# Scores in eight tiles over four banks, output projection by 128x128 products, width transform beside q and k

**Profile.** How to read it: one execution, slowest core, us unless ns; L and a number is a source line. 1 busy time by engine, 2 the same in 40 slices (tenths; PEclk the granted TensorE clock), 3 DMA queues, 4 the chain that set the end, 5 groups by cost and what they waited for, 6 DMA issues and landing times. The chain is left out here.

```text
span 2898.9 us, 147349 instructions; the slowest of 8 cores (2867.0 to 2898.9 us)
## 1 busy us (share of the span) xinstructions
PE 2764.8 (95%) x64006; PEld 2057.9 (71%) x64006; DVE 2141.3 (74%) x2871; ACT 1969.3 (68%) x5092; POOL 1463.6 (50%) x2052
## 2 busy tenths in 40 slices
PE   8997999999999999999999999999999999988875
PEld 1116787877777877788777777877777877867532
DVE  8985777777778777788777777777777877860443
ACT  5655777777777777777777777777777777760200
POOL 0003555666666666666666666666666666650000
PEclk8888889999999999999999999999999999995655
DMA  9992212111111111111122222222222222117499
GB/s 304 338 321 100 79 64 79 64 64 64 64 64 64 64 64 64 64 64 64 64 78 93 93 93 93 93 93 92 93 93 92 93 92 92 49 52 261 156 329 327
DMA packets 68440, 331.09 MB, mean 114 GB/s; under 512 B 26132, under 2 KB 27028, under 8 KB 31448
## 3 DMA queue, kind: packets, MB, share of 16 engines
q1 hardware_dynamic: 67800, 321.66, 31.9%
HBM read 254.26 MB, written 67.37 MB: 111 GB/s over the span
## 5 line engine op out<-in xcount | busy, mean ns | idle before, releaser
L825 POOL TENSOR_SCALAR k_heads<-k_sb,head_mask 128x256 f32<-128x256 f32 x1024 | 477.0, 478 | 906.8 <-ACT k_sb L685 906.8
L650 ACT ACTIVATE probs<-turn_bank 128x512 f32<-128x512 f32 x1024 | 557.2, 595 | 199.9 <-PE turn_bank L545 187.7
L737 DVE TENSOR_REDUCE peak<-score_banks 128x16 f32<-128x1024 f32 x512 | 622.4, 1216 | 24.9 <-PE score_banks L529 24.1
L741 DVE TENSOR_TENSOR shifted<-score_banks,peak 128x1024 f32<-128x1024 f32 x512 | 626.9, 1224 | 17.5
L529 PEld LDWEIGHTS score_banks<-k_heads,q_sb 32*64 32x64 f32 x16384 | 448.9, 133 | 195.9 <-issue 194.8
L529 PE MATMUL score_banks<-k_heads,q_sb 32*64 32x128 f32 x16384 | 576.6, 276 | 6.0 <-DVE shifted L741 3.2
L676 ACT ACTIVATE v_diag<-yv_bank 64x128 f32<-64x128 f32 x2048 | 554.3, 271 | 26.4 <-PE yv_bank L514 8.4
L545 PE MATMUL turn_bank<-ident,shifted 128*128 128x128 f32 x4096 | 564.9, 281 | 0.0
L545 PEld LDWEIGHTS turn_bank<-ident,shifted 128*128 128x128 f32 x4096 | 442.7, 141 | 89.3 <-issue 89.2
L780 DVE TENSOR_TENSOR xs<-qk_banks,xs 128x256 f32<-128x256 f32 x512 | 217.4, 425 | 314.4 <-ACT k_sb L685 271.8
L859 POOL TENSOR_TENSOR shared<-shared,mod_cur 128x512 f32<-128x512 f32 x256 | 325.4, 1272 | 231.5 <-DVE sum_sq L805 231.5
(11 more groups left out here) (120 smaller groups left out, 2572.8 us busy)
## 6 DMA issues: line engine op xcount, KB each, us to landing
p_x<-in_x SPq DMA_DIRECT2D x64, 1024.0 KB, 7.1
shared<-in_x_t SPq DMA_DIRECT2D x64, 1024.0 KB, 5.0
xs<-in_x SPq DMA_DIRECT2D x64, 1024.0 KB, 5.1
x<-xs SPq DMA_DIRECT2D x28, 1024.0 KB, 4.4
shared<-x SPq DMA_DIRECT2D x16, 1024.0 KB, 17.1
out<-xs SPq DMA_DIRECT2D x16, 1024.0 KB, 18.4
out<-shared SPq DMA_DIRECT2D x16, 1024.0 KB, 18.6
xs<-x SPq DMA_DIRECT2D x12, 1024.0 KB, 16.5
```

The lines of the kernel that those rows point to most:

```text
L650: nc.scalar.activation(probs[:, t % 2, UP * u:UP * u + UP].rearrange("p a g h n -> p (a g h n)"), turn_bank[u][:], ACT.Exp)\
L737: nc.vector.tensor_reduce(peak[:, t % 2, :], rows, axis=AX.X, op=ALU.max).then_inc(peak_ok, 1)
L741: nc.vector.tensor_tensor(shifted[:, t % 2].rearrange("p g w h n -> p (g w h) n"), rows, peak[:, t % 2, :].unsqueeze(2).to_broadcast([P, C ...
L825: last = nc.gpsimd.tensor_scalar(k_heads[:, c % 4, :, :, h, :].rearrange("p o w n -> p (o w) n"), k_sb[:, c % 2].rearrange("p o w n -> p ( ...
```

**Starting point.**

- median of 3 runs: 2883.62 us (2883.14 to 2885.16)
- the profiled execution: its time, its span: 2900.72 us, 2898.9 us (slowest of 8 cores; fastest 2867.0)
- busy in the span: PE, weight loads: 2764.8 us (95%), 2057.9 us (71%)
- busy: DVE, ACT, POOL: 2141.3 (74%), 1969.3 (68%), 1463.6 us (50%)
- mean granted TensorE clock of that core: 0.928
- DVE maximum, subtraction: mean of one: 1216 ns, 1224 ns, 512 of each
- ACT copies of V: mean of one: 271 ns, 2048 of them

**Task.**

```python
def _L0_conv_ref(vid, ...):            # attention in patches of 8x8 pixels, 4 heads of 16
    x = vid.reshape(t, nh, PS, nw, PS, c).transpose(0, 1, 3, 2, 4, 5).reshape(t * nh * nw, PS * PS, c)
    qkv = jnp.einsum('bnc,dc->bnd', x + modulator[None], w_qkv) + b_qkv
    q, k, v = jnp.split(qkv, 3, axis=-1)            # each to (B, heads, 64, 16); q * scale
    attn = jax.nn.softmax(jnp.einsum('bhnd,bhmd->bhnm', q, k), axis=-1)
    out = jnp.einsum('bhnm,bhmd->bhnd', attn, v)    # back to (B, 64, 64)
    return jnp.einsum('bnc,dc->bnd', out, w_proj) + b_proj   # back to the image

def _L1_conv_ref(x, W_real, W_imag):   # 32 x 17 Fourier modes of the image, mixed over channels
    spec = rfftn(x); ...; conv_modes = jnp.einsum('bimn,mnio->bomn', xs, Wc); ...; return irfftn(conv)

x = x + _L0_conv_ref(_gn(x), ...)      # x: (4, 512, 512, 64), float32
x = x + _L1_conv_ref(_gn(x), ...)
```

**Patch.** The scores of one step go to four banks, 256 columns of each, and alternate windows go to the other half of the partitions, so that eight tiles of 32x64 of the array are used where four were. The turn has no banks of its own; it writes over the first two score banks. The output projection is two products of 128x128 with the whole block matrix where it was eight of 64x64. The width transform writes beside q and k instead of beside V. q and k are moved together by ScalarE, with one bias, the rest of k's bias is added where GpSimd masks it, and VectorE's move of q is gone. The maximum and subtraction go in two halves, values and sums come one step later, and the order of the calls in each tick is changed.

```diff
-        qk_banks, score_banks = bank("qk_banks", 2), bank("score_banks", 2)
-        turn_bank = [bank(f"turn_bank{i}") for i in range(2)]
-        value_bank, yv_bank = bank("value_bank"), bank("yv_bank")
+        qk_banks, score_banks = bank("qk_banks", 2), bank("score_banks", 4)
+        value_bank, v_bank = bank("value_bank"), bank("v_bank")
...
             def scores(s, t):
                 wait_item(pe, kh_ok, s, -1, NC, t + 1)
-                wait_item(pe, q_ok, s, -1, NC, t + 1)
-                wait_item(pe, shift_ok, s, -1, NC, t)
-                for pair in range(CH):
-                    for half in range(2):
-                        for g in range(2):
-                            rows = slice(64 * half + 32 * g, 64 * half + 32 * g + 32)
-                            o = 512 * g + P * pair
-                            last = nc.tensor.matmul(score_banks[64 * half:64 * half + 64, o:o + P],
-                                                    q_sb[rows, t % 4, pair % 2, pair // 2, :],
-                                                    k_heads[rows, t % 4, pair % 2, pair // 2].rearrange("p h n -> p (h n)"),
-                                                    start=True, stop=True)
+                wait_item(pe, qk_ok, s, -1, NC, t + 1)
+                wait_item(pe, shift_ok, s, -1, 2 * NC, 2 * t)
+                wait_item(pe, probs_ok, s, -1, NU, UN * (t - 1))
+                for twin in range(UP):
+                    for odd in range(2):
+                        for half in range(2):
+                            for g in range(2):
+                                rows = slice(64 * half + 32 * g, 64 * half + 32 * g + 32)
+                                to, o = 64 * (half ^ odd), 512 * (2 * half + g) + P * twin
+                                last = nc.tensor.matmul(score_banks[to:to + 64, o:o + P],
+                                                        qk_sb[rows, t % 4, odd, 0, twin, :],
+                                                        k_heads[rows, t % 4, odd, twin].rearrange("p h n -> p (h n)"),
+                                                        start=True, stop=True)
             def turn(s, t):
-                wait_item(pe, shift_ok, s, -1, NC, t + 1)
+                wait_item(pe, shift_ok, s, -1, 2 * NC, 2 * t + (3 if live(s, -1, t + 1) else 2))
                 for u in range(UN):
                     wait_item(pe, probs_ok, s, -1, NU, UN * t + u - 1)
-                            o = (2 * j + g) * P
-                            last = nc.tensor.transpose(turn_bank[u][:, o:o + P],
-                                                       shifted[:, t % 2, g, UP * u + j].rearrange("p h n -> p (h n)"),
+                            o = 512 * u + (2 * twin + g) * P
+                            last = nc.tensor.transpose(score_banks[:, o:o + P],
+                                                       shifted[:, t % 2, u, g, twin].rearrange("p h n -> p (h n)"),
...
             def project_out(s, c):
                 for i in range(2):
                     tok = heads[:, (s + off) % 2, 2 * r + i].rearrange("p w j -> p (w j)")
-                    for side in range(2):
-                        for half in range(2):
-                            rows, to = slice(64 * half, 64 * half + 64), slice(64 * side, 64 * side + 64)
-                            o = 512 * (half ^ side) + 3 * P + C * i
-                            last = nc.tensor.matmul(qk_banks[to, o:o + C], tok[rows, to], w_out[rows, rows],
-                                                    start=True, stop=True)
+                    last = nc.tensor.matmul(qk_banks[:, 512 * i + 3 * P:512 * i + 4 * P], tok, w_out[:], start=True, stop=True)
...
             def tick(s, c):                      # TensorE
                 scores(s, c - 2)
+                if c in (3, 7) and live(s, -3):
+                    wait_item(pe, y_ok, s, -3, 2, c // 4 + 1)
+                project_out(s, c)
+                project_v(s, c)
+                project_qk(s, c)
+                if c in (2, 6):
+                    width_transform(s, c // 4)
                 turn(s, c - 3)
-                project_v(s, c)
-                project_out(s, c)
-                project_qk(s, c)
-                values(s, c - 3)
-                if c in (0, 4):
-                    width_transform(s, c // 4)
+                values(s, c - 4)
...
-            def move_k(s, t):                    # ScalarE
+            def move_qk(s, t):
-                wait_item(act, q_ok, s, -1, NC, t + 1)
-                wait_item(act, kh_ok, s, -1, NC, t - 1)
-                nc.scalar.activation(k_sb[:, t % 2].rearrange("p o w n -> p o (w n)"), halves(P, 2 * P), ACT.Identity,
-                                     bias=b_in[:, 1:2]).then_inc(k_ok, 1)
+                wait_item(act, qk_ps, s, -1, NC, t + 1)
+                if t in (2, 6) and live(s, -3):
+                    wait_item(act, y_ps, s, -3, 2, t // 4 + 1)
+                wait_item(act, kh_ok, s, -1, NC, t - 3)
+                wait_item(act, score_ps, s, -1, NC, t - 3)
+                nc.scalar.activation(qk_sb[:, t % 4].rearrange("p o i w n -> p o (i w n)"), halves(0, 2 * P), ACT.Identity,
+                                     bias=b_q[:, 0:1]).then_inc(qk_ok, 1)
...
             def tick(s, c):                      # ScalarE
+                move_qk(s, c)
+                if c in (2, 6):
+                    move_modes(s, c // 4)
+                exponentials(s, c - 3)
+                spread_v(s, c)
+                inverse_sums(s, c - 4)
                 if c % 2 == 1:
                     square(s, c)
-                exponentials(s, c - 3)
-                spread_v(s, c)
-                move_k(s, c)
-                inverse_sums(s, c - 3)
-                if c in (0, 4):
-                    move_modes(s, c // 4)
...
             def tick(s, c):                      # VectorE
-                less_maximum(s, c - 2)
-                move_q(s, c)
+                less_maximum(s, c - 2, 0)
+                normalise(s, c - 5)
+                less_maximum(s, c - 2, 1)
                 residual(s, c)
-                normalise(s, c - 3)
...
             def mask_k(s, c):                    # GpSimd
                 for h in range(2):
-                    last = nc.gpsimd.tensor_scalar(k_heads[:, c % 4, :, :, h, :].rearrange("p o w n -> p (o w) n"),
-                                                   k_sb[:, c % 2].rearrange("p o w n -> p (o w) n"), head_mask[:, h:h + 1], 1.0,
-                                                   ALU.mult, ALU.mult)
+                    last = nc.gpsimd.tensor_scalar(k_heads[:, c % 4, :, :, h, :], qk_sb[:, c % 4, :, 1], b_q[:, 1:2],
+                                                   head_mask[:, h:h + 1], ALU.add, ALU.mult)
```

More of the change, by code:

```diff
@@ L342, in pass2 @@
     CONSTS = 8 * 16
-    ZEROED = 5
+    ZEROED = 6
     SET_STEPS = 5
@@ L350, in pass2 @@
         xt = shared[:, 0:XT * WP * N].rearrange("p (s w n) -> p s w n", s=XT, n=N)
-        q_sb = sb("q_sb", [P, 4, 2, 2, N])
-        k_sb = sb("k_sb", [P, 2, 2, 2, N])
+        qk_sb = sb("qk_sb", [P, 4, 2, 2, 2, N])
         k_heads = sb("k_heads", [P, 4, 2, 2, 2, N])
@@ L355, in pass2 @@
         ones_diag = sb("ones_diag", [P, 2, HD])
-        peak = sb("peak", [P, 2, CH * NH])
-        shifted = sb("shifted", [P, 2, 2, CH, 2, N])
-        probs = sb("probs", [P, 2, CH, 2, 2, N])
+        peak = sb("peak", [P, 2, 2, 2, CH])
+        shifted = sb("shifted", [P, 2, 2, 2, 2, 2, N])
+        probs = sb("probs", [P, 2, 2, 2, 2, 2, N])
         log_sum = sb("log_sum", [P, 2, CH, N])
@@ L367, in pass2 @@
         w_v = sb("w_v", [P, P])
-        b_q = sb("b_q", [P, 1])
+        b_q = sb("b_q", [P, 2])
         mod_cur = sb("mod_cur", [P, N])
@@ L381, in pass2 @@
         xt_sum = sem("xt_sum")
-        qk_ps, v_ps, q_ok, k_ok, vd_ok = sem("qk_ps"), sem("v_ps"), sem("q_ok"), sem("k_ok"), sem("vd_ok")
+        qk_ps, v_ps, qk_ok, vd_ok = sem("qk_ps"), sem("v_ps"), sem("qk_ok"), sem("vd_ok")
         kh_ok = sem("kh_ok")
@@ L401, in ended @@
         def ended(c):
-            return (-2, c - 3) if c >= 3 else (-3, c + 5)
+            return (-2, c - 5) if c >= 5 else (-3, c + 3)
         def folding(c):
-            return (-2, c // 2 - 2) if c >= 5 else (-3, c // 2 + 2)
+            return (-2, 0) if c == 7 else (-3, (c + 1) // 2)
         def halves(lo, hi):
@@ L489, in project_qk @@
                     return
-                wait_item(pe, k_ok, s, -1, NC, c)
+                wait_item(pe, xt_sum, s, -1, NG, NG)
+                wait_item(pe, qk_ok, s, -1, NC, c)
                 tok = xt[:, (s - 1) % XT, CH * c:CH * (c + 1), :]
@@ L507, in project_v @@
                 wait_item(pe, vd_ok, s, -1, NC, c)
[L508 to L511, removed]
                 for q in range(2):
                     tok = xt[:, (s - 1) % XT, CH * c + 2 * q:CH * c + 2 * q + 2].rearrange("p w n -> p (w n)")
```

(82 more changed lines are left out.)

**Estimate beforehand.** The prediction took TensorE to bound the long middle stage. From 2883.6 us it took 113 for shorter steps and added 40 for waits, about 2811 us; range 2745 to 2890 us.

**Effect.** The edit cost 1.8% of the run time.

The changed kernel took 2937.31 us (median) against 2884.39 us of the kernel before: ratio 1.0182, 95% interval 1.0159 to 1.0205. It is slower, by 1.6 to 2.0%.

A forecast was written before the change was run, and what follows sets the result against it.

The forecast's parts named there:

- the bound in the middle stage: Long middle stage: TensorE sets the time, busy 790.65 of 800 us, so a step's change counts 512 times.
- The scores were put at 0.56 us: Scores of each step on TensorE: eight tiles cut their 1.04 us to 0.56, minus 0.48 us.
- The output projection by 128x128 products was put at 0.26 us more: Output projection of each step on TensorE: from 0.28 us to 0.54, what V's four products cost.
- The net of minus 0.22 us a step: TensorE's path in each of 512 steps: scores minus 0.48, output projection plus 0.26, about minus 113 us in all.
- a loop in which the scores wait for the exponentials of ScalarE: Scores wait for exponentials of two steps before, behind ScalarE's q and k move: about 4.2 us, returning 0.08 a step, 40 us.
- a forecast step of 4.35 us: Length forecast for one step of the middle stage after the change, against 4.575 us before.
- that the width transform would lengthen these steps: On two steps in eight the width transform lengthens the ScalarE loop of about 4.2 us; no separate size given.
- The way to the other side: ScalarE loop closes last in every step at 4.7 us, 0.125 more than now: about 2948 us; chance of slower 0.18.

**Why the prediction was wrong.**

The forecast was 2811 us, faster by 2.5%; measured was 2937 us, slower by 1.8%. The main cause: a typical one of the 512 steps of pass 2 takes TensorE 4.35 us before and after, because the 0.41 us that the scores save go to the output projection (0.27) and to the turn and the q and k products (0.09 and 0.05), whose neighbours in the new order have other tile shapes. So nothing is gained. The loss of 44 us is accounted for, but only in part shown: the typical step with a width transform (125 of them) got 0.25 us longer, 31 us in all, and the end of the pass 8 us. With the few long steps counted in, the steps with a transform grew by 8 us and the others by 29, because the long steps (58 us before, 63 after) came to lie in the others.

- That TensorE is the bound in the middle stage held: it is busy 791.80 of 800 us after, 790.65 before. With VectorE's maximum shortened, so that the turn's input was ready 0.50 us early, the step stayed 4.35 us.
- The scores were put at 0.56 us by eight tiles at once, a saving of 0.48. They took 0.62, a saving of 0.41. The size was nearly right, but the eight tiles were not the reason: with the loops exchanged so that eight products go to four tiles and then eight to the other four, they took 0.65. The four tiles of the kernel before shared two PSUM banks, those of the changed kernel have four; that this is the reason fits the starts of the instructions (four every 0.11 us before, eight after) and was not tested by itself.
- The output projection by 128x128 products was put at 0.26 us more and took 0.27 more, from 0.28 to 0.55.
- The net of minus 0.22 us a step is the step that failed. It took every other call's cost as fixed while their order changed. The turn went from 0.93 to 1.02 us when the values followed it instead of V, whose shape it shares, and q and k from 0.55 to 0.60 when V preceded them instead of the output projection of 64x64 products. Minus 0.41, plus 0.27, plus 0.14 is nothing. The same 16 instructions of the old output projection held 0.28 us beside q and k and 0.39 us between two other shapes, and moving them back beside q and k shortened V, output projection, q and k together from 1.63 to 1.44 us, q and k from 0.60 to 0.55 among them. So the effect of the neighbour is shown for the output projection and for q and k; for the turn it is inferred, as no run put V behind it again. The Trainium skill (TensorEngine Tiling (Array Packing), Tiling Modes) says that a change of the tiling mode drains TensorE; the trace agrees, with calls that became 0.05 to 0.11 us longer when a neighbour of their shape was replaced by one of another.
- Waits were forecast to give back 0.08 us a step, 40 us, through a loop in which the scores wait for the exponentials of ScalarE, 4.2 us long. The loop was sized well, though its 0.2 us of latencies came from no row: in the typical step the exponentials end 4.10 us after the scores' start, 0.25 us before the next scores. But it was set beside a forecast step of 4.35 us, which is the mean of all steps before (4.575) less 0.22. The typical step before was 4.35 already, and 0.22 less would have been below the loop.
- Measured was no wait in typical steps, and 0.25 us in one step of four, 0.06 on average; that the width transform would lengthen these steps was said. Half of it is a wait: the scores stand for exponentials that ScalarE starts late, since the move of q and k waits for the transform. The other half is the transform's own place between two other shapes. With the transform moved beside the values these steps fell from 5.04 to 4.78 us and the kernel took 1.0141 times the kernel before instead of 1.0182, with overlapping intervals.
- The way to the other side that was named, a loop through ScalarE of 4.7 us in every step, did not happen; that its 2948 us came near the measured time is chance. The loop that was just missed leads through VectorE: 4.31 us, as the last steps show, in which V, q and k are done and the turn still waits for the subtraction.

Three things were not settled. Stalls inside TensorE's calls, for which the trace names no wait, grew with the old output projection in the new order (mean step 4.65 us at a median of 4.31), and they made that run slower by about 55 us than the changed kernel. The number of PSUM banks was not varied by itself. And how much of the 44 us the place of the width transform explains is open between the 12 us of the run that moved it and the 31 us of the medians.

**What to carry to other kernels.**

Cost a call on TensorE by the distance to the next call's start, and together with its neighbours: here a call that was moved between other tile shapes became 0.05 to 0.11 us longer. When a saving on a full engine is predicted, list every loop of dependencies that lies just beneath the present step. Here TensorE's own work of 4.35 us, a loop through VectorE of 4.31 and a chain through ScalarE that held 4.47 in another order left at most 0.05 us of a typical step to the changes tried. Compare a loop with the typical step, not with the mean over all of them. Check what limits a packed product (tiles or PSUM banks) before paying for more tiles.

**What the runs showed of the hardware.**

Scores of 32 instructions on four tiles took 1.03 us where their row groups shared two PSUM banks, 0.65 where each had its own bank and the tiles came four after four, and 0.62 with eight tiles in turn over the four banks: twice as many tiles in turn over the same banks brought 0.03 us. The output projection of a step held TensorE 0.55 us as two float32 products of 128x128 (half of the matrix zeros), and 0.28 us as eight products of 64x64 on four tiles beside q and k, 0.39 us between other shapes.
